# Two engines more in a weighted sum: ScalarE weighs and GpSimd adds every fourth tile, VectorE keeps three

## The chip, the cores and the metric

The kernel runs on one core of a Trainium2 chip. Its time is the device time of one execution in microseconds (us). Engines are named as in the profile: PE (TensorE), DVE (VectorE), ACT (ScalarE), POOL (GpSimd) and SP (SyncE, which here only issues DMAs). Each follows its own list of instructions in order; they wait for each other through semaphores.

## What is computed

The reference is a small transformer on an input of 4 x 512 tokens with 256 features: attention, a mixture of experts, a second attention, the same mixture of experts again, each on a normalised input and added to it. The change is in the last step of the second mixture. Cut to that:

```python
_, idx = jax.lax.top_k(scores + expert_bias, K)          # K = 4 of 32 experts
topv = jnp.take_along_axis(scores, idx, axis=1)
topv = topv / (topv.sum(axis=-1, keepdims=True) + 1e-20)
out = sum_k topv[:, k] * clamped_swiglu(flat, expert idx[:, k])
return x + out + clamped_swiglu(flat, shared expert)
```

## The kernel before

The 2048 tokens are 16 tiles of 128, one token to a partition; `X` holds them in SBUF as 128 x 16 x 256 f32. Four tiles make a batch (`TJ` = 4, `NB` = 4, `NT` = 16).

`experts` is one mixture stage; it runs as stage "a" in the middle of the program and as stage "b" at its end. The tokens' rows were scattered by expert into `dispatched`. For 48 pairs of expert tiles, PE, ACT and DVE compute the expert's output, and POOL's `send_back` (L1996) stores each with an indirect DMA into `results`, where every token has K = 4 rows of 256 next to each other. In stage "a" the sum of these rows is made by the attention that follows (L1585, DVE, written out). In stage "b" `out` is given and `experts` makes it itself, after all indirect stores have landed.

That last sum is what this document is about. SP loads tile n's four rows, 128 x 1024 f32 or 512 KB, into one of eight buffers `yk[0..7]` (L2082; `yk[0..3]` lie in the memory of `xT_all`, `yk[4..7]` in that of `words`, and the profile calls them so). The first eight loads have no further wait. The next eight each wait until the tile that used the buffer is summed. `put(b)` (L2075) stores a batch of four tiles of `X` to `out` when they are summed; puts 0 and 1 stand in SP's list behind the fourth and the eighth load of the second round.

DVE does all the arithmetic: for each tile and each k it computes X = yk[:, k] * weight[:, n, k] + X in one SCALAR_TENSOR_TENSOR of 128x256 (L2370), 64 in all, in a loop of two rounds over eight tiles. Two tiles are interleaved, since each of a tile's four instructions needs the result of the one before (`part_sum`). ACT has nothing to do in this stage, and neither has POOL after its wait for the stores; POOL ends its block with a DRAIN (L1780) before the barrier of all engines.

Of the kernel before, what the change touches and what calls it, by code (L numbers as in the profile page):

```python
# [17 lines left out]
ALU = mybir.AluOpType  # L18
ACT = mybir.ActivationFunctionType
# [4 lines left out]
NB, T = 4, 512  # L24
TJ = T // P
NT = NB * TJ
# [4 lines left out]
E, I, K = 32, 128, 4  # L31
# [1732 lines left out]
def experts(nc, sb, xs_d, y_d, down_d, out, tag, r, arena, stage, xT_all=None):  # L1764
# [6 lines left out]
    X, ps, const, Wgu = sb["X"], sb["ps"], sb["const"], sb["Wgu"]  # L1771
# [3 lines left out]
    RING, BACK = 4, 8  # L1775
# [4 lines left out]
    with ExitStack() as ctx:  # L1780
# [3 lines left out]
        def sem(name):  # L1784
            sems.append(nc.alloc_semaphore(f"{name}_{tag}"))
            return sems[-1]

        rows, weight, count = r.rows, r.weight, r.count
# [28 lines left out]
        yk = [halves[q * 2 // BACK].rearrange("p (q k d) -> p q k d", k=K, d=D)[:, q % (BACK // 2)] for q in range(BACK)]  # L1817
# [20 lines left out]
            sem("t_gs"), sem("t_eq"), sem("t_dest"), sem("t_sum"), sem("t_int"), sem("t_in"), sem("t_to"))  # L1838
        back = [sem(f"back{k}") for k in range(BACK)]
        part_sum, summed, put_out = sem("part_sum"), sem("summed"), sem("put_out")  # L1840

        L_UP, L_TH, L_DOWN = 1, 2, 3
        STEPS = NPAIR + L_DOWN

        def at_step(p, lag):

            return [p - lag] if 0 <= p - lag < NPAIR else []
# [80 lines left out]
        def evac_y(act, p):  # L1928

            act.wait_ge(t_y_psum, p + 1)  # L1930
            if p >= RING:
                act.wait_ge(stored[p % RING], 32 * (p // RING))
            act.activation(ys[:, p % RING], p_y2[p % 2], ACT.Copy).then_inc(t_y, 1)  # L1933
# [124 lines left out]
        @block.sync  # L2058
        def _(sp):
            sp.dma_start(Wd[:, :, :], down_d).then_inc(wd_in, 16)  # L2060
            sp.wait_ge(plan_ready, 2)
            sp.wait_ge(r.sent, 16 * NT * K)
            for p in range(NPAIR):
                load_pair(sp, p)
            for q in range(RING):
                sp.wait_ge(stored[q], 32 * NPAIR // RING)
            if out is None:
                return
            y_v = y_d.rearrange("(t p k) d -> p t (k d)", p=P, k=K)
            out_v = out.rearrange("(t p) d -> p t d", p=P)  # L2070

            def put(b):

                sp.wait_ge(summed, TJ * (b + 1))
                sp.dma_start(out_v[:, TJ * b:TJ * (b + 1), :], X[:, TJ * b:TJ * (b + 1), :]).then_inc(put_out, 16)  # L2075

            for g in range(NT // BACK):
                for q in range(BACK):
                    if g >= 1:

                        sp.wait_ge(summed, BACK * (g - 1) + q + 1)
                    sp.dma_start(yk[q].rearrange("p (o k) d -> p o (k d)", o=1), y_v[:, BACK * g + q:BACK * g + q + 1, :]  # L2082
                                 ).then_inc(back[q], 16)
                    if g >= 1 and q % TJ == TJ - 1:
                        put((BACK * (g - 1) + q) // TJ)
            for b in range((NT - BACK) // TJ, NB):
                put(b)
            sp.wait_ge(put_out, 16 * NB)

        @block.gpsimd  # L2090
        def _(pool):
            pool.memset(ones[:, :], 1.0).then_inc(set_up, 1)
            pool.memset(one_e[:, :], 1.0).then_inc(set_up, 1)
            pool.wait_ge(set_up, 2)
            for k in range(SENT, NT * K):
                r.send(pool, k // (TJ * K), k % (TJ * K))
            for p in range(NPAIR):
                send_back(pool, p)
            for q in range(RING):
                pool.wait_ge(stored[q], 32 * NPAIR // RING)  # L2100

        @block.scalar
        def _(act):
            def sigmoid_shared(b):

                act.wait_ge(clipped, b + 1)
                act.activation(s_sg[:, :], s_gu[:, 0, :], ACT.Sigmoid).then_inc(sig_ready, 1)

            def keep_tiles(k):

                for i in range(TJ * k, TJ * k + TJ):
                    keep_tile(act, i)

            def score(q):

                r.exponent(act, q)
                r.logarithm(act, q)
                r.root(act, q)

            if stage == "a":  # L2120
                keep_tiles(0)
                r.deviation(act, 3)
                keep_tiles(1)
                score(2)
                r.take_ranks(act, 2)
                sigmoid_shared(0)
                keep_tiles(2)
                score(3)
                sigmoid_shared(1)
                r.take_ranks(act, 3)  # L2130
                keep_tiles(3)
            else:
                r.deviation(act, 3)
                r.take_ranks(act, 2)
                keep_tiles(0)
                sigmoid_shared(0)
                score(3)
                r.take_ranks(act, 3)
                sigmoid_shared(1)
            sigmoid_shared(2)  # L2140
            sigmoid_shared(3)
            for p in range(STEPS):
                for q in at_step(p, L_DOWN):
                    evac_hT(act, q)
                for q in at_step(p, 0):
                    evac_xT(act, q)
                for q in at_step(p, L_UP):
                    sigmoid(act, q)
                for q in at_step(p, L_DOWN):
                    evac_y(act, q)  # L2150

        @block.tensor
        def _(pe):
# [68 lines left out]
        def _(v):  # L2222
# [131 lines left out]

            if out is None:
                return
            with v.Fori(0, NT // BACK) as g:
                for pair in range(BACK // 2):
                    before = (K - 1) * (BACK * g + 2 * pair)
                    for k in range(K):  # L2360
                        for i in range(2):
                            q = 2 * pair + i
                            n = BACK * g + q
                            x = X[:, bass.ds(n, 1), :].rearrange("p o d -> p (o d)")
                            w = weight[:, bass.ds(n, 1), k:k + 1].rearrange("p o k -> p (o k)")
                            if k == 0:
                                v.wait_ge(back[q], 16 * (g + 1))
                            else:
                                v.wait_ge(part_sum, before + 2 * (k - 1) + i + 1)
                            v.scalar_tensor_tensor(out=x, in0=yk[q][:, k, :], scalar=w, in1=x, op0=ALU.mult, op1=ALU.add  # L2370
                                                   ).then_inc(summed if k == K - 1 else part_sum, 1)
            v.wait_ge(summed, NT)
    return sems + r.sems


# [73 lines left out]
```

## Time and profile before

| | us |
|---|---|
| median of three timed runs | 1321.33 |
| lowest and highest | 1315.98, 1324.23 |
| the profiled execution, whole | 1329.25 |
| its span, first to last instruction | 1327.5 |
| DVE busy in the span | 759.6 (57%) |
| PE busy in the span | 1023.5 (77%) |
| POOL busy in the span | 437.3 (33%) |
| ACT busy in the span | 571.5 (43%) |

The shares are means over very different stages. The stage with the change is the last 35 us of the span, so what matters is read there: which engine has no gap, which waits for what, and how full the DMA engines are. A row of the timeline gives the start in us from the span's beginning, the time it covers, the engine (with q where it is the engine's sequencer, as for a DMA issue), line, operation, what is written and read, the count of instructions merged, and in brackets idle time before it with what ended it.

### The profile page before, as it was taken

How to read it: one execution, taken by the hardware profiler on the slowest of the kernel's cores; microseconds unless marked ns; L12 is line 12 of the kernel's file. 1: busy time of each engine (PE TensorE's matmuls, PEld its weight loads, DVE VectorE, ACT ScalarE, POOL GpSimd, SP SyncE). 2: the span in 40 equal slices, each digit the busy share in tenths (PEclk: the TensorE clock that was granted, in tenths of full speed). 3: DMA queues.
4: the chain of work that ended last, by engine and by line, in shares of the span. 5: the costliest groups of instructions: out<-in, count | busy, mean ns of one | idle time of the engine just before them, and what ended most of it. 6: DMA issues, size and time to landing. Idle time of an engine off the chain costs nothing. (4 is left out here: it accounts for less than half of the span.)

```text
span 1327.5 us, 22821 instructions
## 1 busy us (share of the span) xinstructions
PE 1023.5 (77%) x6832; PEld 693.5 (52%) x6832; DVE 759.6 (57%) x2362; ACT 571.5 (43%) x1060; POOL 437.3 (33%) x469
## 2 busy tenths in 40 slices
PE   4798899988656799994566978959858566999970
PEld 2445455555343678883343544625635334878860
DVE  4646465564456466662595781462584373666647
ACT  2356554548341344452223715706437331444530
POOL 1312122121576155564400201102003563555550
PEclk8778787768767899997688998979977777999985
DMA  9999940014252344450700006000001343444418
GB/s 363 415 413 413 414 180 1 0 55 208 89 205 98 100 123 141 137 150 5 283 1 4 2 1 265 1 3 0 2 4 50 145 154 102 132 133 139 149 54 307
DMA packets 71731, 180.53 MB, mean 136 GB/s; under 512 B 12002, under 2 KB 41650, under 8 KB 70844
## 3 DMA queue, kind: packets, MB, share of 16 engines
q1 hardware_dynamic: 56264, 145.08, 30.1%
q0 software_dynamic: 15360, 34.13, 7.3%
q8 instruction: 55, 0.90, 0.3%
q14 instruction: 52, 0.43, 0.1%
HBM read 73.56 MB, written 113.97 MB: 141 GB/s over the span
## 5 line engine op out<-in xcount | busy, mean ns | idle before, releaser
L589 ACT ACTIVATE s_a_sb<-ps 128x1024 f32<-128x1024 f32 x96 | 84.4, 881 | 113.0 <-PE ps L808 112.9
L1996 POOL DMA_INDIRECT results<-rows_mix_a_sb,toi_mix_a_sb x96 | 94.7, 987 | 93.2 <-ACT rows_mix_a_sb L1933 74.3
L1996 POOL DMA_INDIRECT results<-words_sb,toi_mix_b_sb x96 | 95.5, 994 | 87.2 <-ACT words_sb L1933 69.4
L808 PE MATMUL ps<-qT_a_sb,kT_a_sb 32*128 32x256 f32 (+1 forms) x768 | 116.7, 430 | 9.6 <-ACT kT_a_sb L641 5.9
L1367 ACT ACTIVATE pr_b_sb<-ps 128x1024 f32<-128x1024 f32 x96 | 84.1, 882 | 62.0 <-PE ps L1529 51.0
L963 DVE TENSOR_TENSOR pr_a_sb<-s_a_sb 128x1024 f32<-128x1024 f32 x64 | 61.5, 961 | 85.0 <-POOL s_a_sb L546 81.5
L546 POOL TENSOR_SCALAR_AFFINE_SELECT s_a_sb<-s_a_sb 128x512 f32<-128x512 f32 x64 | 47.2, 739 | 190.5 <-ACT s_a_sb L589 190.5
L808 PEld LDWEIGHTS ps<-qT_a_sb,kT_a_sb 32*128 32x128 f32 x768 | 73.6, 223 | 54.0 <-issue 37.7
L1686 DVE TENSOR_REDUCE nm_b_sb<-ps 128x2 f32<-128x256 f32 (+3 forms) x128 | 94.6, 816 | 1.4 <-PE ps L1502 1.2
L1252 POOL TENSOR_TENSOR words_sb<-words_sb 128x512 f32<-128x512 f32 x16 | 19.0, 1187 | 229.4 <-ACT words_sb L1314 229.4
L1886 PE MATMUL ps<-Wgu_sb,xT_mix_a_sb 128*128 x384 | 93.3, 387 | 0.0
L390 POOL DMA_INDIRECT dispatched<-words_sb x64 | 63.3, 988 | 90.5 <-DVE words_sb L369 71.6
L1886 PE MATMUL ps<-Wgu_sb,xT_mix_b_sb 128*128 x384 | 92.7, 385 | 0.0
L1526 PE MATMUL ps<-st_b_sb 99*128 99x256 bf16 (+1 forms) x384 | 70.9, 279 | 21.2 <-DMA st_b_sb<-maxima 11.8
L1500 PE MATMUL ps<-st_b_sb 96*128 96x128 bf16 (+3 forms) x256 | 63.6, 309 | 21.7 <-DVE nm_b_sb L1686 15.1
L1886 PEld LDWEIGHTS ps<-Wgu_sb,xT_mix_a_sb 128*128 128x128 f32 x384 | 70.9, 195 | 8.0
L1886 PEld LDWEIGHTS ps<-Wgu_sb,xT_mix_b_sb 128*128 128x128 f32 x384 | 70.6, 194 | 7.8
L390 POOL DMA_INDIRECT dispatched<-rows_mix_a_sb,posi_mix_a_sb x64 | 64.5, 1008 | 26.1 <-issue 17.7
L1940 DVE TENSOR_SCALAR gu_mix_a_sb<-ps 128x512 f32<-128x512 f32 x48 | 33.2, 691 | 59.7 <-PE ps L1886 59.7
L1940 DVE TENSOR_SCALAR gu_mix_b_sb<-ps 128x512 f32<-128x512 f32 x48 | 33.2, 691 | 58.3 <-PE ps L1886 58.3
L1526 PEld LDWEIGHTS ps<-st_b_sb 99*128 99x128 bf16 x384 | 39.1, 106 | 47.5 <-issue 24.8
L823 PE MATMUL ps<-pr_a_sb,Vs_a_sb 128*32 128x256 f32 (+1 forms) x768 | 63.4, 407 | 0.0
(372 smaller groups left out, 2344.5 us busy)
## 6 DMA issues: line engine op xcount, KB each, us to landing
dispatched<-Wgu_sb SPq DMA_DIRECT2D x4, 16896.0 KB, 96.0
Wgu_sb<-gate_up SPq DMA_DIRECT2D x2, 8448.0 KB, 24.0
xs_mix_a_sb<-dispatched SPq DMA_DIRECT2D x96, 132.0 KB
xs_mix_b_sb<-dispatched SPq DMA_DIRECT2D x96, 132.0 KB
Wgu_sb<-results SPq DMA_DIRECT2D x8, 1024.0 KB, 14.6
Wd_mix_a_sb<-down SPq DMA_DIRECT2D x1, 4224.0 KB, 15.8
Wd_mix_b_sb<-down SPq DMA_DIRECT2D x1, 4224.0 KB
xT_all_sb<-results SPq DMA_DIRECT2D x8, 512.0 KB, 7.0
```

Of the source, the lines that this page charges most:

```text
L390: pool.indirect_dma_start(self.xs_d, bass.IndirectOffsetOnAxis(ap=self.posi[:, t, k:k + 1], axis=0), self.rows[:, t, :], None).then_inc(se ...
L589: act.activation(s2[:, u % 3, :, 0:w], scores[u % 2][:, :, 0:w], ACT.Square).then_inc(s_read, 1)
L808: mm = pe.matmul(scores[u % 2][:, i, 0:w], kT[r:r + 32, b % 2, chunk, i % 2, mt * P:(mt + 1) * P], qT[r:r + 32, b % 2, chunk, qc * 256 + o ...
L823: mm = pe.matmul(oacc[c % 2][32 * i:32 * i + 32, off:off + w], Vs[:, b % 2, mt, 4 * g + i, :], pr[:, u % 3, i, 0:w], start=(mt == 0), stop ...
L963: v.tensor_tensor(pr[:, u % 3, :, 0:w], s, s, ALU.mult).then_inc(pD_ready, 1)
L1367: act.activation(pr[:, (u - 1) % 3, :, 0:w], src, ACT.Exp).then_inc(p_ready, 1)
L1500: pe.matmul(ps[:, bank, 0:(j + 1) * P], st[0:KS, 0, h, j * P:(j + 1) * P], st[0:KS, 1, h, 0:(j + 1) * P], start=True, stop=False)
L1526: mm = pe.matmul(scores[(u - 1) % 2][:, i, 0:w], st[0:KR, 1, h, mt * P:(mt + 1) * P], st[0:KR, 0, h, qc * 256 + off:qc * 256 + off + w], s ...
L1686: v.tensor_reduce(nm[:, j, 2 * hp:2 * hp + 2], ps[:, bank:bank + 2, 0:(j + 1) * P], AX.X, ALU.max, negate=True).then_inc(m_read, 1)
L1886: mm = pe.matmul(p_gu[p % 2][:, i, :], xT[:, p % 2, i, c, :], up[i][c], start=(c == 0), stop=(c == 1))
L1940: v.tensor_scalar(gu[:, p % 2], p_gu[p % 2], CLIP, -CLIP, ALU.min, ALU.max).then_inc(t_clip, 1)
L1996: pool.indirect_dma_start(y_d, CLS(ap=toi[:, p % RING, i:i + 1], axis=0), ys[:, p % RING, i, :], None, bounds_check=NRES - 1, oob_is_err=F ...
```

## The change

In every batch the fourth tile (n = 4b + 3) leaves DVE. ACT multiplies each of its four rows by its weight in place (L2173 of the new kernel), and POOL adds them to `X` one after the other (L2113), each waiting for the weighed row and for its own last add. DVE's loop is replaced by code written out: three tiles are interleaved, 48 instructions in all (L2389). SP's loads and stores wait on `summed` for DVE's tiles and on `summed_pool` for the fourth.

```diff
             def put(b):
-                sp.wait_ge(summed, TJ * (b + 1))
+                sp.wait_ge(summed, (TJ - 1) * (b + 1))
+                sp.wait_ge(summed_pool, b + 1)
...
-                    if g >= 1:
-                        sp.wait_ge(summed, BACK * (g - 1) + q + 1)
+                    b, j = divmod(BACK * (g - 1) + q, TJ)
+                    if g >= 1 and j == TJ - 1:
+                        sp.wait_ge(summed_pool, b + 1)
+                    elif g >= 1:
+                        sp.wait_ge(summed, (TJ - 1) * b + j + 1)
...
+            for b in range(NB):
+                n = TJ * b + TJ - 1
+                for k in range(K):
+                    pool.wait_ge(weighed, K * b + k + 1)
+                    if k > 0:
+                        pool.wait_ge(part_pool, (K - 1) * b + k)
+                    pool.tensor_tensor(X[:, n, :], X[:, n, :], yk[n % BACK][:, k, :], ALU.add
+                                       ).then_inc(summed_pool if k == K - 1 else part_pool, 1)
...
+            for b in range(NB):
+                n = TJ * b + TJ - 1
+                act.wait_ge(back[n % BACK], 16 * (n // BACK + 1))
+                for k in range(K):
+                    y = yk[n % BACK][:, k, :]
+                    act.activation(y, y, ACT.Identity, scale=weight[:, n, k:k + 1]).then_inc(weighed, 1)
...
-            with v.Fori(0, NT // BACK) as g:
-                for pair in range(BACK // 2):
-                    before = (K - 1) * (BACK * g + 2 * pair)
-                    for k in range(K):
-                        for i in range(2):
...
+            D_T = TJ - 1
+            for b in range(NB):
+                for k in range(K):
+                    for j in range(D_T):
+                        n = TJ * b + j
+                        if k == 0:
+                            v.wait_ge(back[n % BACK], 16 * (n // BACK + 1))
+                        else:
+                            v.wait_ge(part_sum, (K - 1) * D_T * b + D_T * (k - 1) + j + 1)
+                        v.scalar_tensor_tensor(out=X[:, n, :], in0=yk[n % BACK][:, k, :], scalar=weight[:, n, k:k + 1],
+                                               in1=X[:, n, :], op0=ALU.mult, op1=ALU.add
+                                               ).then_inc(summed if k == K - 1 else part_sum, 1)
```

POOL's list at the end of the program before the change: the indirect stores to `results`, and then the end of the block.

```order
L2092 MEMSET ones_mix_b_sb 128x128
L2093 MEMSET one_e_mix_b_sb 128x32
L390 DMA dispatched<-words_sb 65536x264 x32
L1996 DMA results<-words_sb,toi_mix_b_sb 8192x256 x96
L1780 UNCONDITIONAL_BRANCH
```

And after it, with four adds for each batch (two of the four groups read `xT_all`, two `words`):

```order
L2097 MEMSET one_e_mix_b_sb 128x32
L390 DMA dispatched<-words_sb 65536x264 x32
L1997 DMA results<-words_sb,toi_mix_b_sb 8192x256 x96
L2113 TENSOR_TENSOR X_sb<-X_sb,xT_all_sb 128x256 x4
L2113 TENSOR_TENSOR X_sb<-X_sb,words_sb 128x256 x4
```

So the adds stand behind the last indirect store, and POOL's end of block stands behind the adds.

DVE's list at the end of the program, after the change: the last rows of the experts' work, and then the sum, twelve instructions to a batch; again the batches take their buffers from `xT_all` and from `words` in turn.

```order
L1946 TENSOR_TENSOR sg_mix_b_sb<-sg_mix_b_sb,gu_mix_b_sb 128x256
L1953 TENSOR_TENSOR h_mix_b_sb<-sg_mix_b_sb,gu_mix_b_sb 128x256
L1981 TENSOR_TENSOR tom_mix_b_sb<-tom_mix_b_sb,inside_mix_b_sb 128x2
L1989 TENSOR_TENSOR toi_mix_b_sb<-tom_mix_b_sb,beyond_mix_b_sb 128x2
L2389 SCALAR_TENSOR_TENSOR X_sb<-xT_all_sb,weight_sb,X_sb 128x256 x12
L2389 SCALAR_TENSOR_TENSOR X_sb<-words_sb,weight_sb,X_sb 128x256 x12
```

Before it, each of the loop's 32 summing instructions had register and wait instructions of the sequencer between it and the next, as in this piece of the loop's body (L2369 is the wait for the instruction two places earlier, L2370 the sum):

```order
L2369 REGISTER_ALU
L2370 ISA
L2370 SCALAR_TENSOR_TENSOR X_sb<-words_sb,weight_sb,X_sb 128x256
L2370 ISA
L2370 REGISTER_ALU
```

These sequencer instructions are gone, and a fourth of the summing instructions with them.

## Rows read from the trace of the kernel before

**Rows 1.** Timeline of the last 44 us, all engines, from POOL's last stores on.

```profile
1290.04 0.98 POOL L1996 DMA_INDIRECT results<-words_sb,toi_mix_b_sb  x1 [0.30 <-issue]
1292.19 1.76 SPq L2082 DMA_DIRECT2D xT_all_sb<-results  x4
1293.98 1.91 SPq L2082 DMA_DIRECT2D words_sb<-results  x4
1295.77 0.48 DVE L2370 SCALAR_TENSOR_TENSOR X_sb<-xT_all_sb,weight_sb,X_sb 128x256 f32 x1 [12.31 <-DMA xT_all_sb<-results]
...
1299.51 4.96 SPq L2082 DMA_DIRECT2D xT_all_sb<-results  x4
1301.18 2.86 DVE L2370 SCALAR_TENSOR_TENSOR X_sb<-xT_all_sb,weight_sb,X_sb 128x256 f32 x7 [0.73 <-DMA xT_all_sb<-results]
...
1316.85 6.42 DVE L2370 SCALAR_TENSOR_TENSOR X_sb<-words_sb,weight_sb,X_sb 128x256 f32 x16
```

**Rows 2.** L2370 from 1301.1 on (ns min/median/max), and DVE's timeline at 1299.9.

```profile
L2370 DVE SCALAR_TENSOR_TENSOR X_sb<-words_sb,weight_sb,X_sb x32: 476/478/482, 1304.0 to 1322.8; 128x256 f32 x32
L2370 DVE SCALAR_TENSOR_TENSOR X_sb<-xT_all_sb,weight_sb,X_sb x23: 476/480/485, 1301.2 to 1316.5; 128x256 f32 x23
...
1299.97 0.48 DVE L2370 SCALAR_TENSOR_TENSOR X_sb<-xT_all_sb,weight_sb,X_sb 128x256 f32 x1
```

**Rows 3.** Single transfers: issue by SP's timeline; KB and us to landing beneath each.

```profile
xT_all_sb<-results SPq DMA_DIRECT2D x1, 512.0 KB, 3.3
...
1293.04 0.43 SPq L2082 DMA_DIRECT2D xT_all_sb<-results  x1
xT_all_sb<-results SPq DMA_DIRECT2D x1, 512.0 KB, 6.7
...
1294.96 0.45 SPq L2082 DMA_DIRECT2D words_sb<-results  x1
words_sb<-results SPq DMA_DIRECT2D x1, 512.0 KB, 9.8
...
1299.51 0.32 SPq L2082 DMA_DIRECT2D xT_all_sb<-results  x1
xT_all_sb<-results SPq DMA_DIRECT2D x1, 512.0 KB, 7.8
...
1310.01 0.32 SPq L2082 DMA_DIRECT2D words_sb<-results  x1
words_sb<-results SPq DMA_DIRECT2D x1, 512.0 KB, 6.5
...
1323.30 0.37 SPq L2075 DMA_DIRECT2D out<-X_sb  x1
out<-X_sb SPq DMA_DIRECT2D x1, 512.0 KB, 2.9
```

**Rows 4.** Busy time by stretches; the last three are PE clock, DMA share, GB/s.

```profile
1302.00:1303.50 1.50, 0.00 (x0) 0.00 (x0) 1.50 (x5) 0.00 (x0) 0.00 (x0) 0.50 1.06 423
...
1317.00:1318.50 1.50, 0.00 (x0) 0.00 (x0) 1.50 (x5) 0.00 (x0) 0.00 (x0) 0.50 0.78 277
...
1321.50:1323.00 1.50, 0.00 (x0) 0.00 (x0) 1.50 (x5) 0.00 (x0) 0.00 (x0) 0.50 0.00 0
```

**Rows 5.** The same sum in the attention stage (L1585): timeline at 706 and 740; L1585 whole.

```profile
706.90 3.25 DVE L1585 SCALAR_TENSOR_TENSOR X_sb<-Wgu_sb,weight_sb,X_sb 128x256 f32<-128x256 f32 x8
...
740.06 4.16 DVE L1585 SCALAR_TENSOR_TENSOR X_sb<-Wgu_sb,weight_sb,X_sb 128x256 f32<-128x256 f32 x8
...
740.68 1.27 POOL L1252 TENSOR_TENSOR words_sb<-words_sb 128x512 f32<-128x512 f32 x1 [3.02 <-ACT words_sb L1314]
...
L1585 DVE SCALAR_TENSOR_TENSOR X_sb<-Wgu_sb,weight_sb,X_sb x64: 469/478/1383, 633.5 to 743.7; 128x256 f32<-128x256 f32 x64
```

**Rows 6.** Two-input instructions of POOL, and an ACT instruction of 256 words (ns min/median/max).

```profile
L1252 POOL TENSOR_TENSOR words_sb<-words_sb x16: 1154/1158/1417, 652.2 to 928.5; 128x512 f32<-128x512 f32 x16
...
L1259 POOL TENSOR_TENSOR words_sb<-words_sb x32: 662/669/804, 654.2 to 931.5; 128x256 bf16<-128x256 f32 x32
...
L1926 ACT ACTIVATE sg_mix_b_sb<-gu_mix_b_sb x48: 416/417/418, 1121.6 to 1281.9; 128x256 f32<-128x256 f32 x48
```

**Rows 7.** POOL's drains at the ends of blocks, and the indirect stores ahead of two.

```profile
L1780 POOLq DRAIN  x2: 7892/7894/7895, 619.7 to 1292.4; - x2
...
L1780 POOLq DRAIN  x1: 7892/7892/7892, 1292.4 to 1292.4; - x1
...
L407 POOLq DRAIN  x1: 17142/17142/17142, 343.1 to 343.1; - x1
...
L390 POOL DMA_INDIRECT dispatched<-rows_mix_a_sb,posi_mix_a_sb x11: 956/960/1452, 343.8 to 357.2; - x11
...
L1051 POOLq DRAIN  x1: 17957/17957/17957, 1037.1 to 1037.1; - x1
...
L390 POOL DMA_INDIRECT dispatched<-words_sb x13: 956/956/962, 1036.1 to 1051.3; - x13
```

## What it does to the time

> **What bounds the kernel now.** The change touches only the last stage, so I read the trace from its end. The order of work in the last 44 us [rows 1] shows POOL's last indirect store at 1290.04, eight loads of weighed-sum input issued by SyncE from 1292.19 on, and DVE alone from 1295.77. The summing instruction of L2370 runs in bursts with two short gaps until 1301.18, and without any gap after it: the 55 instructions left [rows 2] end at 1323.27 (16.85 + 6.42 in the last row of rows 1). The last store to `out` is issued at 1323.30 and lands 2.9 us later [rows 3], at 1326.20; the span ends at 1327.5. PE and ACT do nothing in this stage. So from 1301 on DVE is the bound, and the end follows it at a fixed distance of 4.2 us (1327.5 less 1323.3).
>
> The next limit is close behind. By stretches [rows 4] the DMA engines are full at about 400 GB/s until about 1319 and empty at 1320 to 1323. The 15th load is issued at 1310.01 and lands 6.5 us later, at 1316.5 [rows 3]; the 7th lands at 1294.96 + 9.8 = 1304.8 and the 9th at 1299.51 + 7.8 = 1307.3 [rows 3], which is 1.27 us for each of two transfers between. By that step the 8th lands at about 1306.0 and the 16th at about 1317.8. The loads are paced by bandwidth, and DVE reads the last four tiles only from 1316.85 on. A faster DVE could thus gain 2 to 3 us and no more.
>
> **The change, part by part.** *DVE.* 64 summing instructions become 48. Their pitch: eight of the same form (L1585, in an earlier stage, written out and not in a loop) take 3.25 us with 0.48 for one [rows 5], so (3.25 - 0.48)/7 = 0.396 us. In the loop of before sixteen take 6.42 [rows 1], or (6.42 - 0.48)/15 = 0.396. Loop registers and waits therefore cost nothing beside it, and dropping them saves nothing. Taken away are 16 x 0.396 = 6.3 us of DVE work.
>
> *Three interleaved tiles.* The first row of four now needs the third tile before anything else can follow. It lands at 1293.04 + 6.7 = 1299.74 [rows 3] and DVE used it at 1299.97 [rows 2]; I take 1300.0. In that order DVE has done 2 instructions by then, where before it had done 9 by 1301.18. From 1300.0 on 46 are left: 46 x 0.396 = 18.2 us, plus 0.08 for the longer last one.
>
> *POOL against DVE.* The 16 adds read two tiles in SBUF while DVE's instruction reads two as well. Eight summing instructions alone take 3.25 us; eight others, in which a POOL TENSOR_TENSOR of 128x512 runs, take 4.16 [rows 5]. One DVE instruction in them shows 1383 ns where the median is 478. The POOL instruction shows 1.27 there against a least time of 1.154. So they did not run side by side: DVE lost 0.91 us, which is the POOL time alone less 0.25. No row has a POOL add of 128x256 f32. A two-input POOL instruction of 256 words with bf16 output has 669 ns, one of 512 words f32 1158 [rows 6]; I take 0.65, since the word count is that of the first, and a DVE loss of 0.65 - 0.25 = 0.40 for each add. Sixteen adds: 6.4 us. The bounds are 0.55 for an add (loss 0.30, in all 4.8) and 1.15 (loss 0.90, in all 14.4). A loss of 0, if small adds slip through, is a rival below.
>
> The Trainium skill, page SBUF — State Buffer, section Who interferes with whom, says of this that a VectorE instruction with two SBUF inputs contends with a GpSimd instruction that reads SBUF, and that the loser waits for the whole instruction. The trace agrees, with its 0.91 us. The skill's page GPSIMD Engine Reference, section Performance versus the Vector engine, gives about 2.6 cycles an element for a two-input add; at its 1.2 GHz that is an estimate of 0.55 us for 256 words, and with it the sum would come out at no change.
>
> Every add meets a busy DVE, since DVE has no gap after 1300. So DVE ends at 1300.0 + 18.2 + 0.08 + 6.4 = 1324.7, against 1323.27: **+1.4 us**. What was taken from DVE is given back as waiting, and the late start is the rest.
>
> *ACT.* Four weighings of 256 words a batch, about 0.42 us each by the nearest row [rows 6], on an idle engine and no SBUF input shared with POOL or DVE; its own four follow each other faster than POOL can add. Only the first of each batch is ahead of an add. No new function table is in its order. Cost on the path: nothing. Without that cover it would be 0.42 us at the last batch.
>
> *POOL's chain.* Each add waits for the one before: about 0.65 + 0.15 us with the DVE instruction that slips between, 3.2 us a batch. The last batch starts at 1317.8 + 0.1 + 0.42, so about 1318.4, and ends at 1321.8, before DVE's 1324.7. It is not last.
>
> *SyncE.* The 9th load waited for a tile summed at 1299.5 and now waits for about 1304.5 (8 of the 46 instructions after 1300.0, 3.2 us, and three adds' losses, 1.2); it lands at the earliest 3.3 later [rows 3], at 1307.8, against 1307.3. The 12th load waits for POOL's last add of the batch, also about 1304.6. The first eight transfers keep the DMA engines full until 1306, so about half a microsecond of them is lost. DVE needs these tiles at about 1312, so this costs nothing. If DVE were not held up, it would be the next thing that is late. Stores stand behind loads in SyncE's order as before.
>
> The sum against the profiled execution: 1327.5 + 1.4 = 1328.9 us of span. That execution took 1329.25 us in all, and the three timed runs have a median of 1321.33; I lay the same +1.4 on the median: **1322.7 us**, a change of 0.1%.
>
> **The rivals.** (a) *POOL's closing drain becomes last.* In before POOL's drain after its last indirect store takes 7.892 us, 1292.4 to 1300.3, and nobody waits for it [rows 7]. The same 7.895 stands at the end of the earlier expert stage. Now the drain stands behind the adds. If its time is due when it is issued, it runs 1322.0 to 1329.9 and the barrier comes 2.3 us after SyncE's own end at about 1327.6: +3.7, 1325.0 us. For it: the same time twice. Against it: two other drains, issued before indirect stores that were still to run, end at 360.3 and 1055.1, within 3.1 and 3.8 us of the start of the last of these [rows 7], so the 7.9 may be work that the stores leave behind and that 30 us of summing hide.
>
> (b) *No blocking,* the other side. Were a 256-word add to pass DVE freely, DVE would follow the loads: the 15th tile at 1316.5, then ten instructions, end 1320.7. POOL's chain on the 16th tile then decides: 1318.4 + 4 x 0.65 + 3 x 0.1 = 1321.3, 2.0 before DVE's 1323.3 of now: span -2.0, **1319.3 us**. It holds where DVE's loss per add is below (1323.3 - 1318.4)/16 = 0.3 us (46 instructions alone end at 1300.0 + 18.3); at 0.3 it is a tie. Against it stand the two values of rows 5.
>
> (c) *Slow adds.* At 1.15 us an add DVE's end comes 8 us later than in my sum: +9.4, 1330.7 us. Only the 512-word row speaks for it.
>
> **How the numbers follow.** Chances: forecast 0.45, (a) 0.27, (b) 0.15, (c) 0.08, others 0.05. The three runs of before span 8.2 us, 5.4 below the median and 2.9 above it, and the profiled execution is 7.9 above; this is wider than all cases but (c), so the range is set by it around 1319.3 to 1325.0: 1315.5 to 1330. Faster or slower by over 1% (13 us, about what a measurement of this kernel can tell from no change) needs something beyond every case: faster 0.02, slower 0.03, within 1% 0.95.
>
> **What would show it.** Right: DVE's pitch stays 0.396 where no add runs, and is about 0.8 around each add, as one long DVE instruction; POOL's adds at 0.65 alone and up to 0.35 longer beside DVE; DVE busy without a gap from 1300 to about 1324.7; DMA engines idle in short stretches before the end; POOL's drain at the end short. Wrong: DVE's instructions all at 0.48 (b); POOL's drain of 7.9 us as the chain's last piece (a); adds over 1 us (c); or a gap in which DVE waits for a load after 1306, which I price at nothing.

## The result and the profile after

The changed kernel takes 1330.22 us (median of 18 runs), the kernel before 1321.96 (18 runs of its own): 1.007 of before, 95% interval 1.0043 to 1.0097. It is 0.7% slower, less than the 1% I had called the limit of what can be told, and told apart all the same, since there were more runs.

All times of the last stage are given from here on from the issue of its first load (1292.19 in [rows 1], 1291.54 after), which takes out what the rest of the program varies by. The stage lasted 1327.5 - 1292.19 = 35.3 us before and 1334.8 - 1291.54 = 43.2 after: +7.9 us, nearly the whole +8.3 of the medians.

The timeline of the changed kernel's last 44 us; it answers to [rows 1].

```profile
1291.54 1.76 SPq L2086 DMA_DIRECT2D xT_all_sb<-results  x4
...
1298.53 5.98 DVE L2389 SCALAR_TENSOR_TENSOR X_sb<-xT_all_sb,weight_sb,X_sb 128x256 f32<-128x256 f32 x10 [1.55 <-DMA xT_all_sb<-results]
...
1303.27 2.14 SPq L2086 DMA_DIRECT2D xT_all_sb<-results  x4
1304.43 6.72 DVE L2389 SCALAR_TENSOR_TENSOR X_sb<-words_sb,weight_sb,X_sb 128x256 f32<-128x256 f32 x12
...
1305.87 1.71 ACT L2173 ACTIVATE words_sb<-words_sb,weight_sb 128x256 f32<-128x256 f32 x4 [4.36 <-DMA words_sb<-results]
...
1317.72 4.83 DVE L2389 SCALAR_TENSOR_TENSOR X_sb<-words_sb,weight_sb,X_sb 128x256 f32<-128x256 f32 x12
1319.16 1.70 ACT L2173 ACTIVATE words_sb<-words_sb,weight_sb 128x256 f32<-128x256 f32 x4 [5.73 <-DMA words_sb<-results]
1319.75 5.99 POOL L2113 TENSOR_TENSOR X_sb<-X_sb,words_sb 128x256 f32<-128x256 f32 x4 [3.81 <-ACT words_sb L2173]
```

Twelve DVE instructions take 6.72 us beside four adds and 4.83 without. That is 0.47 us for each add. In the last batch it is the other way round: DVE's twelve run at full pace from 1317.72 on, and POOL's four adds take 5.99 us, to 1325.74.

The instructions by line (ns min/median/max) answer to [rows 2] and [rows 6]: the sums, the adds, and POOL's closing drain.

```profile
L2389 DVE SCALAR_TENSOR_TENSOR X_sb<-xT_all_sb,weight_sb,X_sb x24: 472/480/984, 1294.9 to 1317.3; 128x256 f32<-128x256 f32 x24
L2389 DVE SCALAR_TENSOR_TENSOR X_sb<-words_sb,weight_sb,X_sb x24: 472/473/948, 1304.4 to 1322.1; 128x256 f32<-128x256 f32 x24
...
L2113 POOL TENSOR_TENSOR X_sb<-X_sb,xT_all_sb x8: 723/728/1013, 1300.5 to 1315.2; 128x256 f32<-128x256 f32 x8
L2113 POOL TENSOR_TENSOR X_sb<-X_sb,words_sb x8: 721/725/3397, 1306.5 to 1325.0; 128x256 f32<-128x256 f32 x8
...
L1780 POOLq DRAIN  x1: 8669/8669/8669, 1325.0 to 1325.0; - x1
```

An add takes 0.72 us alone. One of them shows 3.40. The drain is issued at 1325.0 while the last add runs, and ends at 1333.7, 7.9 us after that add. In the kernel before it was over by 1300.3 [rows 7]. The stretches of the DMA engines (last two columns: share, GB/s) answer to [rows 4] and show a hole that was not there:

```profile
1301.50:1302.50 1.00, 0.00 (x0) 0.00 (x0) 1.00 (x2) 0.01 (x1) 0.86 (x2) 0.50 1.04 426
1302.50:1303.50 1.00, 0.00 (x0) 0.00 (x0) 1.00 (x2) 0.00 (x0) 0.86 (x2) 0.50 0.69 279
1303.50:1304.50 1.00, 0.00 (x0) 0.00 (x0) 1.00 (x3) 0.00 (x0) 0.33 (x1) 0.50 0.42 61
1304.50:1305.50 1.00, 0.00 (x0) 0.00 (x0) 1.00 (x4) 0.00 (x0) 0.00 (x0) 0.50 0.83 307
```

The ninth load is issued 11.7 us after the first, where it was 7.3. ACT starts on the eighth tile only when it has landed, at 1305.87, yet the engines carry next to nothing from 1303.5 to 1304.5: the first eight loads kept them full to about 12 us, some 2 us less than until the last of these tiles landed. The 16th tile is there at 27.6 (ACT's start at 1319.16), where the pace of before gave 25.6.

### The profile page after: what moved, and what is told of

Its sections match the earlier page's. It is cut to its first block and busy times, and to the rows that moved or that the text cites. A ratio compares the mean times of both kernels' runs of the same rounds, so it can differ in the third digit from the quotient of the medians.

```text
span 1334.8 us, 22717 instructions
## 1 busy us (share of the span) xinstructions
PE 1021.4 (77%) x6832; PEld 693.0 (52%) x6832; DVE 757.5 (57%) x2346; ACT 577.8 (43%) x1076; POOL 452.6 (34%) x485
## 5 line engine op out<-in xcount | busy, mean ns | idle before, releaser
L1941 DVE TENSOR_SCALAR gu_mix_a_sb<-ps 128x512 f32<-128x512 f32 x48 | 33.2, 691 | 59.3 <-PE ps L1887 59.3
L1941 DVE TENSOR_SCALAR gu_mix_b_sb<-ps 128x512 f32<-128x512 f32 x48 | 33.2, 691 | 57.7 <-PE ps L1887 57.7
```

Of the source, the lines that this page charges most:

```text
L1941: v.tensor_scalar(gu[:, p % 2], p_gu[p % 2], CLIP, -CLIP, ALU.min, ALU.max).then_inc(t_clip, 1)
```

## The experiments

A summary first, in us from the stage's first load; "drain" is the end of POOL's closing drain, and "-" stands where there are no adds or the trace shows no landing. Below, each with its text. Ratios are against executions of the kernel before from the same session, whose medians ran from 1315.96 to 1321.96 us. "POOL only writes", "four interleaved, DVE" and "pairs, POOL, drain first" were executed once each, so they have a trace and no ratio.

| kernel | DVE done | POOL's adds done | last store landed | drain | stage |
|---|---|---|---|---|---|
| before | 31.1 | - | 34.0 | 8.1 | 35.3 |
| changed | 31.0 | 34.2 | 37.2 | 42.1 | 43.2 |
| changed, again | 33.7 | 32.6 | 36.6 | 40.5 | 41.7 |
| before, with a late clear | 30.5 | - | 33.4 | 38.7 | 39.8 |
| changed, drain first | 34.4 | 33.7 | 37.3 | 33.8 | 38.6 |
| POOL only writes | 29.1 | 30.0 | 33.0 | 37.9 | 39.0 |
| three of four tiles | 29.0 | - | 31.9 | 8.1 | 33.2 |
| last batch on DVE | 33.1 | 27.3 | 36.0 | 35.2 | 37.3 |
| PE sums the fourth | 31.4 | - | 34.3 | 8.1 | 35.6 |
| four interleaved, DVE | 33.4 | - | 36.3 | 8.1 | 37.6 |
| pairs, POOL, drain first | 31.6 | 32.2 | 35.2 | 32.3 | 36.5 |
| pairs, PE | 29.3 | - | 32.3 | 8.1 | 33.6 |
| pairs, PE, more drains | 29.0 | - | 31.9 | 1.6 | 33.2 |
| before, with a middle drain | 30.3 | - | - | 3.2 | 34.5 |

Each row is one trace. Three rows have the sum of the kernel before unchanged (before, late clear, middle drain), and in them DVE is done at 31.1, 30.5 and 30.3 us. So 0.8 us is what one trace differs from another by itself, and a gain against the 35.3 us of before may be that much smaller than it looks. With POOL's adds the spread is wider: two traces of the same changed kernel have DVE done at 31.0 and 33.7.

### The changed kernel again

> The changed kernel once more, for a second trace of it. Theory: stage 43.3 us, POOL's closing drain ends 7.9 us after its last add, and 11 or more DVE instructions of 0.95 us. Open is the first add of the last batch, which took 3.4 us in the first trace, as DVE's instructions went past it one after the other. If that belongs to the order of the program it is above 3 us again; if it is chance, it is between 0.7 and 1.1 here and the last add ends 2.5 us earlier, with the stage at about 41.

Measured: 1.0098 of before (1.0054 to 1.0142), stage 41.7 us. The drain ends 7.9 us after the last add again, and 13 DVE instructions are long. The interval begins at 7.1 us, a little more than the 6.4 us that the stage lost in this trace; where the rest of the middle value of some 13 us lies was not found. The first add of the last batch took 0.80 us this time; but the first of the third batch took 3.06:

```profile
1299.51 4.82 DVE L2389 SCALAR_TENSOR_TENSOR X_sb<-xT_all_sb,weight_sb,X_sb 128x256 f32<-128x256 f32 x12
...
1302.27 5.69 POOL L2113 TENSOR_TENSOR X_sb<-X_sb,xT_all_sb 128x256 f32<-128x256 f32 x4 [4.94 <-ACT xT_all_sb L2173]
...
1307.38 6.32 DVE L2389 SCALAR_TENSOR_TENSOR X_sb<-words_sb,weight_sb,X_sb 128x256 f32<-128x256 f32 x10 [1.74 <-DMA words_sb<-results]
```

So one add in a run is passed by DVE instruction after instruction until DVE stops; in which batch is not fixed by the program. Here DVE had to wait 1.74 us for a load in the last batch, ran beside all four of its adds and ended behind them. The last add ended 1.6 us earlier than in the first trace, and so did the stage.

### A late clear on POOL in the kernel before

```diff
             for q in range(RING):
                 pool.wait_ge(stored[q], 32 * NPAIR // RING)
+            if out is None:
+                return
+            pool.wait_ge(summed, NT)
+            pool.memset(one_e[:, :], 1.0)
```

> The kernel of before, with one thing more: at the end of the last stage POOL waits until all 16 tiles are summed and then clears a small buffer that nobody reads (128x32). Nothing else moves, and the output is complete. The stage is measured from the issue of its first load to the end of the span: 35.3 us in the kernel before, 43.3 in the changed one. Theory D (POOL's closing drain takes 7.9 us from the end of POOL's last work whenever it is asked for, once indirect stores went before it): the drain starts at about the end of DVE's last sum and ends 7.9 later, some 5.0 us after SyncE's end, so the stage takes about 40.3 us. Rival D2 (the drain is long in the changed kernel because of the adds, or it is work that the stores leave behind and that is over after some 8 us): the drain takes under 0.3 us and the stage 35.3 us.

Measured: stage 39.8 us, with the whole kernel at 1.0006 of before (0.996 to 1.0051), too wide an interval to show 4.5 us. POOL's part in the trace:

```profile
1307.59 0.37 SPq L2075 DMA_DIRECT2D out<-X_sb  x1
1307.71 0.12 POOL L2104 MEMSET one_e_mix_b_sb<- 128x32 f32 x1 [31.79 <-DVE X_sb L2374]
...
L1780 POOLq DRAIN  x1: 8041/8041/8041, 1307.7 to 1307.7; - x1
```

Neither the adds nor any contention is needed: one instruction of 0.12 us, 30 us after the last indirect store, brings a drain of 7.9 us behind it. The drain's time is due when it is asked for. Theory D holds.

### The drain ahead of the adds

```diff
             if out is None:
                 return
+            pool.drain()
             for b in range(NB):
```

> The changed kernel with one instruction more: POOL drains right after its wait for the indirect stores, ahead of its adds. Theory D: this drain takes 7.9 us, from about 0.2 us after the first load's issue to 8.1 after it, and the first add is not due before 8.9; the closing drain then has nothing left and takes under 0.3 us. The stage takes 43.3 - 4.8 = 38.5 us: SyncE's store lands last again. Rival D2 (the adds make the closing drain long, or every closing drain has the 7.9 us): the last drain still takes 7.9 us and the stage 43.3.

```profile
L2107 POOLq DRAIN  x1: 7890/7890/7890, 1285.8 to 1285.8; - x1
...
L1780 POOLq DRAIN  x1: 827/827/827, 1318.7 to 1318.7; - x1
...
L2114 POOL TENSOR_TENSOR X_sb<-X_sb,xT_all_sb x8: 721/728/3570, 1295.1 to 1313.2; 128x256 f32<-128x256 f32 x8
```

The first drain takes 7.89 us where nobody waits. The last shows 0.83 us where under 0.3 was expected, since it is issued while the last add runs; it ends 0.07 us behind that add. The stage takes 38.6 us, as forecast, and the kernel 1.0018 of before (0.9977 to 1.006). One instruction gives back 3.1 to 4.6 us against the two traces of the changed kernel. What is left, 3.3 us over before, is not the drain. One add took 3.57 us here, and DVE waited for two loads in the last batch:

```profile
1311.98 0.48 DVE L2390 SCALAR_TENSOR_TENSOR X_sb<-words_sb,weight_sb,X_sb 128x256 f32<-128x256 f32 x1 [0.47 <-DMA words_sb<-results]
1314.17 5.95 DVE L2390 SCALAR_TENSOR_TENSOR X_sb<-words_sb,weight_sb,X_sb 128x256 f32<-128x256 f32 x10 [1.71 <-DMA words_sb<-results]
```

### POOL writes only

```diff
-                    pool.tensor_tensor(X[:, n, :], X[:, n, :], yk[n % BACK][:, k, :], ALU.add
-                                       ).then_inc(summed_pool if k == K - 1 else part_pool, 1)
+                    elif b > 0:
+                        pool.wait_ge(summed_pool, b)
+                    pool.memset(Wd[:, 0:3, 0:240], 0.0).then_inc(summed_pool if k == K - 1 else part_pool, 1)
```

> The changed kernel with POOL's 16 adds replaced by 16 instructions that only write: they clear 128x720 words of a buffer that nobody reads any more, about 0.73 us each by the rows for 64 and 960 words (0.204 and 0.916), behind the same waits. Every fourth tile is left without its experts' part. Theory L (POOL and DVE exclude each other while both read SBUF twice or at all): no DVE instruction above 0.49 us, pitch 0.396 throughout from the third tile's landing; POOL's at 0.73 in every batch, the last batch too; the stage takes about 39.5 us, with POOL's drain of 7.9 last. Rival L2 (any instruction of POOL holds DVE up): 11 or more DVE instructions of 0.95 us as in the changed kernel, and a stage of 42 to 43 us.

```profile
L2390 DVE SCALAR_TENSOR_TENSOR X_sb<-xT_all_sb,weight_sb,X_sb x24: 475/476/486, 1283.1 to 1301.6; 128x256 f32<-128x256 f32 x24
L2390 DVE SCALAR_TENSOR_TENSOR X_sb<-words_sb,weight_sb,X_sb x24: 475/479/486, 1290.7 to 1308.6; 128x256 f32<-128x256 f32 x24
...
L2115 POOL MEMSET Wd_mix_b_sb<- x16: 697/697/699, 1288.6 to 1309.3; 128x720 f32 x16
```

Sixteen POOL instructions of 0.70 us, and no DVE instruction above 0.486. POOL's being busy is thus not what holds DVE up; an instruction without inputs leaves it alone. The clears differ from the adds in more than the reads (another operation, another buffer), so that it is the reads is the nearest reading and not shown alone. The last store lands at 33.0 where it was 36.6 to 37.3 in the three traces with adds in the same places: the adds cost the stage 3.6 to 4.3 us. The stage's 39.0 us end with the drain.

### Three of four tiles

ACT's and POOL's lines are taken out, and SP waits for the fourth tile's load instead of its sum:

```diff
...
-                        sp.wait_ge(summed_pool, b + 1)
+                        sp.wait_ge(back[q], 16 * g)
...
```

> The changed kernel without the work of ACT and POOL on the fourth tile of each batch: the tile is loaded and stored, but its experts' part is left out. SyncE waits for its load instead of its sum. This is the most that an offload of a fourth could bring. Theory: DVE never holds up more than its own 48 instructions, loads set the pace; the 15th tile lands about 24.3 us after the first load's issue, ten instructions later DVE is done at 28.5, the store lands at 31.6 and the stage takes 32.8 us, 2.5 less than before. Rival (the later issue of the ninth load, about 11 instead of 7.3 us after the first, costs time in the loads): the DMA engines idle for over 0.5 us near 14 us, and the stage takes 34 us or more.

Measured: stage 33.2 us, DVE done at 29.0 (forecast 32.8 and 28.5), whole kernel 1.0019 of before (0.9974 to 1.0063). So with the fourth tile's sum for nothing, at most 2.1 us is to be won in this order of triples. DVE waits for loads 0.8 us before each of the last two tiles:

```profile
1298.62 0.49 DVE L2370 SCALAR_TENSOR_TENSOR X_sb<-words_sb,weight_sb,X_sb 128x256 f32<-128x256 f32 x1 [0.80 <-DMA words_sb<-results]
1299.90 4.05 DVE L2370 SCALAR_TENSOR_TENSOR X_sb<-words_sb,weight_sb,X_sb 128x256 f32<-128x256 f32 x10 [0.79 <-DMA words_sb<-results]
```

The ninth load, issued at 10.2, leaves only a shallow dip.

### Four interleaved, all on DVE

```diff
-            D_T = TJ - 1
+            D_T = TJ
...
```

with SP's and POOL's lines as before, and none of ACT's.

> All 64 sums on DVE, written out, four tiles interleaved: the change's new order without its new engines. Theory (order alone costs little): the fourth tile lands 8.7 us after the first load's issue and DVE has three instructions done by then; 61 more at 0.396 end at 9.0 + 24.2 + 0.1 = 33.2 us, against 31.1 before, and the stage takes 37.3 us. Rival (the written-out code without loop registers is faster, or the order is free): 35.5 us or less.

Measured: stage 37.6 us. The written-out order, without any new engine, costs 2.3 us. Most of it is DVE's late start, as expected: it has three instructions done when the fourth tile lands, and 61 x 0.396 us from there on end at 32.7, 1.6 us after the 31.1 of before. The rest comes with the loads. The ninth is issued at 12.5, and DVE waits for the 12th tile in the second round, a wait that the kernel of before did not have:

```profile
1298.70 5.23 DVE L2367 SCALAR_TENSOR_TENSOR X_sb<-xT_all_sb,weight_sb,X_sb 128x256 f32<-128x256 f32 x13 [0.51 <-DMA xT_all_sb<-results]
1303.86 6.54 DVE L2367 SCALAR_TENSOR_TENSOR X_sb<-words_sb,weight_sb,X_sb 128x256 f32<-128x256 f32 x16
```

### The last batch on DVE

```diff
-            for b in range(NB):
+            for b in range(NB - 1):
                 n = TJ * b + TJ - 1
```

on ACT and POOL, and four tiles in DVE's last batch.

> The changed kernel, but the last batch is all on DVE, four tiles interleaved; ACT and POOL help in the first three batches alone. POOL's last add is done some 25 us after the stage's first load, so its closing drain of 7.9 us ends at 33, before SyncE's store lands. Theory (the loss of the changed kernel is 4.8 us of late drain and 3.2 us of a late last sum, the latter from POOL's chain starved in the last batch): DVE has 50 instructions after the third tile and 12 adds beside them at 0.47 each, so it ends about 7.0 + 19.8 + 5.6 = 32.4 us after the first load's issue against 31.1 before, and the stage takes 36.6 us. Rival (DVE does not get back to the pace, as loads come late behind its waits): 38 us or more, with DVE idle for over 1 us before a load.

Measured: 1.0047 of before (1.0004 to 1.0091), stage 37.3 us. The drain is over at 35.2, before the store lands: as the theory has it. But DVE waits 0.62, 1.63 and 0.28 us for loads in the last batch, so the rival has a part too: 2.5 us of waiting for loads. POOL's first add of the third batch took 3.17 us, which shows in its four:

```profile
1309.19 6.00 POOL L2113 TENSOR_TENSOR X_sb<-X_sb,xT_all_sb 128x256 f32<-128x256 f32 x4 [4.43 <-ACT xT_all_sb L2173]
...
1312.39 0.48 DVE L2390 SCALAR_TENSOR_TENSOR X_sb<-words_sb,weight_sb,X_sb 128x256 f32<-128x256 f32 x1 [0.62 <-DMA words_sb<-results]
1314.50 0.96 DVE L2390 SCALAR_TENSOR_TENSOR X_sb<-words_sb,weight_sb,X_sb 128x256 f32<-128x256 f32 x1 [1.63 <-DMA words_sb<-results]
1315.74 5.23 DVE L2390 SCALAR_TENSOR_TENSOR X_sb<-words_sb,weight_sb,X_sb 128x256 f32<-128x256 f32 x13 [0.28 <-DMA words_sb<-results]
```

### PE sums the fourth tile

```diff
+            for b in range(NB):
+                n = TJ * b + TJ - 1
+                for k in range(K):
+                    pe.wait_ge(weighed, K * b + k + 1)
+                    mm = pe.matmul(p_sum[b], ident, yk[n % BACK][:, k, :], start=(k == 0), stop=(k == K - 1))
+                mm.then_inc(part_pool, 1)
...
```

DVE adds `p_sum[b]` to X behind the first row of the next batch.

> The fourth tile without POOL: ACT weighs its four rows as in the changed kernel, PE adds them in PSUM by four matmuls with the identity matrix, and DVE adds the PSUM sum to X with one instruction, in the batch after, the last one at the end. 52 DVE instructions. The result is complete. Theory L (only POOL's reads hold DVE up): no DVE instruction above 0.49 us; POOL's drain is over early as before; PE's four matmuls of 128x256 take 0.85 each at the lower clock, so the last sum is ready at the 16th landing + 0.1 + 0.5 + 3.4 + 0.2, about 30 us after the first load's issue if that tile lands at 25.7; DVE ends at 30.4 against 31.1 and the stage takes 34.6 us, 0.7 less than before. Rival (moving work off DVE brings nothing in any form, as the stage is set by loads and their late issue): 35.3 us or more.

Measured: 1.0005 of before (0.9949 to 1.0061), stage 35.6 us. No DVE instruction is above 0.485 us, as theory L says, but the stage is no shorter than before, which is the rival's number. The last batch from ACT's weighing to DVE's last addition:

```profile
1304.48 1.71 ACT L2165 ACTIVATE words_sb<-words_sb,weight_sb 128x256 f32<-128x256 f32 x4 [4.70 <-DMA words_sb<-results]
...
1305.04 2.54 PE L2241 MATMUL ps<-words_sb,const_sb 128*128 128x256 f32 x8 [2.63 <-ACT words_sb L2165]
1307.62 0.42 DVE L2386 TENSOR_TENSOR X_sb<-X_sb,ps 128x256 f32<-128x256 f32 x1
```

The 16th tile was there at 27.8, not 25.7. What follows took 3.6 us, not the 4.7 of the forecast, as PE's part took 2.54 instead of 3.4; so the late tile alone took the gain away. The order of three was kept here, and with it the late ninth load (10.5).

### Pairs again: with POOL, and with PE

```diff
-            for b in range(NB):
+            mine = [n for n in range(NT) if n % TJ != TJ - 1]
+            for i in range(0, len(mine), 2):
                 for k in range(K):
-                    for j in range(D_T):
-                        n = TJ * b + j
+                    for m in range(2):
+                        n = mine[i + m]
...
```

This is DVE's loop on the twelve tiles it keeps, with POOL on the fourth tile and the drain first:

> The changed kernel with POOL's drain ahead of its adds and with DVE's twelve-tile share in pairs instead of triples; POOL keeps the fourth tiles. Against the version with the drain ahead and triples (stage 38.6 us) this moves the release of buffers alone. Theory: the ninth load is issued at about 7.3 instead of 12.2 us, the DMA engines have no idle stretch near 12 us, the loads land 1 to 2 us earlier, and DVE, still held up by 16 adds, ends its 48 instructions at about 33: the stage takes 37 us. Rival (release does not matter while POOL holds DVE up, since DVE is then the bound in any case): 38.3 us or more.

Measured: stage 36.5 us against 38.6, with the ninth load at 7.0. The last store lands at 35.2, against 36.6 to 37.3 in the three traces with triples and adds, so pairs are worth 1.4 to 2.1 us even while POOL holds DVE up. That the earlier release of buffers is the cause fits the waits (DVE waited for one load late in the stage, 0.22 us against 2.18), but with one trace it is not shown beyond doubt. One add was passed by 14 DVE instructions here:

```profile
L2114 POOL TENSOR_TENSOR X_sb<-X_sb,xT_all_sb x8: 728/730/6205, 1299.4 to 1318.6; 128x256 f32<-128x256 f32 x8
```

With PE on the first tile of each batch (n = 4b), POOL idle, and DVE on the other twelve in pairs:

> A version meant to beat both. PE sums the first tile of each batch instead of the fourth (ACT weighs it, four identity products in PSUM, one DVE instruction adds it), and DVE takes the other twelve in pairs, as the kernel of before does, so that buffers come free early; POOL does nothing. The result is complete. Theory (what is lost in the changed kernel beside drain and blocking is the late release of buffers by the interleave of three, which leaves the DMA engines idle at 11 to 14 us after the first load): the ninth load is issued before 8 us, the 16th tile lands at 25.6 as before, DVE's last pair ends at 28.6 against 31.1 before, and the stage takes 32.8 us, 2.5 less than before. Rival (the order is free and loads are simply late by chance): the 16th tile lands at 26.5 or later again and the stage takes 34 us or more.

Measured: 0.9947 of before (0.9911 to 0.9983), stage 33.6 us. The trace's part of this is 1.7 us, 0.13%, or 0.9 us against the shortest trace of an unchanged sum. The interval begins at 2.2 us, so the executions gained more than the trace explains. The last batch:

```profile
1301.27 3.78 PE L2241 MATMUL ps<-words_sb,const_sb 128*128 128x256 f32 x8 [4.43 <-ACT words_sb L2165]
1301.97 0.48 DVE L2396 SCALAR_TENSOR_TENSOR X_sb<-words_sb,weight_sb,X_sb 128x256 f32<-128x256 f32 x1 [1.52 <-DMA words_sb<-results]
...
1305.09 0.42 DVE L2386 TENSOR_TENSOR X_sb<-X_sb,ps 128x256 f32<-128x256 f32 x1 [0.26 <-PE ps L2241]
1305.43 3.25 DVE L2396 SCALAR_TENSOR_TENSOR X_sb<-words_sb,weight_sb,X_sb 128x256 f32<-128x256 f32 x8
```

DVE now waits 1.52 us for a load in the last batch. It waits 0.26 us more for PE's eight passes, and its last eight instructions start at 26.1 us.

### What the drain depends on

```diff
             for p in range(NPAIR):
                 send_back(pool, p)
+                if p == 29:
+                    pool.drain()
```

in the kernel before.

> The kernel of before with a drain of POOL more in the middle of each expert stage, after the stores of pair 30 of 48; nothing else changes. It asks what the 7.9 us of the closing drain depend on. In the earlier expert stage that drain has nobody to hide it. If its length grows with the number of indirect stores since the last drain, the middle drain takes some 5 us and the closing ones 2 to 3 us, and the earlier stage ends up to 5 us sooner. If it is a fixed price once there was any store since the last drain, the middle and the closing drains take 7.9 us each; the stores behind the middle one are held up and the kernel is 0 to 8 us slower for each stage.

```profile
L1780 POOLq DRAIN  x2: 2987/2988/2989, 624.3 to 1293.1; - x2
...
L2100 POOLq DRAIN  x2: 9552/10142/10731, 558.6 to 1228.4; - x2
```

The theory of a length that grows holds for the closing drains, and the middle ones came out at neither expectation. The closing drains fell from 7.89 to 2.99 us with 36 stores behind the last drain instead of 96. But the middle ones, 9.6 and 10.7 us with the stores still to run in them, held up the experts: from its first store at 454.0 to its last at 621.9 the earlier stage took 167.9 us, not 162.1, and the kernel 1.0047 of before (1.0004 to 1.009).

With pairs and PE, and a drain behind each eighth pair:

> The version with PE's sums and DVE's pairs, and beside it five drains of POOL in each expert stage, after the stores of pairs 8, 16, 24, 32 and 40 of 48. The run with one drain in the middle showed 3.0 us for a closing drain with 36 stores since the last one, against 7.9 with 96. Theory (the length grows with the stores since the last drain, and short ones fit between the stores, since POOL is idle for some 0.7 us in each pair): each drain behind 16 stores takes about 1.4 us, nothing of the experts' pace is lost, the closing drain of the earlier stage takes 1.4 instead of 7.9 us, and the kernel is 6 us faster than the version without them, some 8 us or 0.6% faster than before. Rival (each drain has a fixed part that holds up the stores, which the experts then wait for): the earlier stage's stores end 3 us or more later, and the kernel is no faster than the version without the drains, 0.995 of before.

The earlier stage's stores before, then this kernel's, its closing drains, and the first load of the attention that follows:

```profile
L1996 POOL DMA_INDIRECT results<-rows_mix_a_sb,toi_mix_a_sb x96: 977/978/1215, 455.2 to 617.3; - x96
...
L1209 SPq DMA_DIRECT2D Wgu_sb<-results x8: 386/508/2741, 628.7 to 635.9; - x8
```

```profile
L1999 POOL DMA_INDIRECT results<-rows_mix_a_sb,toi_mix_a_sb x96: 977/980/1277, 448.8 to 612.8; - x96
...
L2106 POOLq DRAIN  x10: 3984/4176/7434, 474.1 to 1249.8; - x10
...
L1780 POOLq DRAIN  x2: 1351/1352/1353, 615.2 to 1277.4; - x2
...
L1209 SPq DMA_DIRECT2D Wgu_sb<-results x8: 385/496/2762, 617.7 to 624.9; - x8
```

The closing drain is as forecast. The extra ones are not: they take 4.0 to 7.4 us each where 1.4 was expected, with stores still to run in them. From the first store to the attention's first load it is 628.7 - 455.2 = 173.5 us before and 168.9 here: 4.6 us gained, with 1.9 of the 6.5 us of drain given back in the stores. The timed ratio is 0.997 (0.9934 to 1.0007); it does not tell this kernel from the one without the extra drains (0.9947) or clearly from before. What the extra drains bring to the whole kernel stays open; in the trace it is there.

## Why the prediction was wrong, point by point

**The case.** I gave 0.45 to "blocking, with the drain hidden" and 0.27 to rival (a), the drain at the end. Rival (a) is what happened. My argument against it, that the 7.9 us might be work the stores leave behind and the sums hide, fell with the late clear: 30 us later the drain was as long. I priced the rival at 2.3 us over the forecast, since I took SyncE's end as 1327.6 and the adds' end as 1321.8; the drain itself was sized right. It outlasted the last store's landing by 4.9 and 3.9 us in the two traces, as the adds ended late.

**POOL's chain, "It is not last".** This step failed. I had the last batch's adds end at 29.6 us (1321.8), and they ended at 34.2 and 32.6. Two terms of it were wrong. The 16th tile came at 27.6 and 28.6 instead of 25.6, and a waiting add can be passed: the 3.40 us one lost 2.7 us while six DVE instructions went by. ACT's first weighing took 0.51 us and not 0.42, a small part. I had counted on POOL getting in between any two, from the two cases in [rows 5].

**SyncE, "so this costs nothing".** This step failed too, and I had seen its cause. I had the ninth load at 12.3 us (1304.5), and it came at 11.7; but I priced the hole at half a microsecond of the DMA engines with slack behind. I had the engines full until the eighth tile landed, near 1306 or 13.8 us, and they ran dry at about 12. The hole was over a microsecond deep, and the 16th tile came 2 to 3 us late. In the first trace only POOL's last batch paid for that, as DVE had no gap behind the third tile; in the second trace, and with the drain first, DVE waited 2.2 us for tiles in the last batch too. Pairs take back 1.4 to 2.1 us, one trace against three. How much of the 16th tile's delay is the hole, and how much the later loads' own waits, was not separated.

**"POOL against DVE."** The mechanism held, the size was a little low: 0.47 us of DVE for each add, not 0.40, as an add takes 0.72 and not 0.65; the difference is still 0.25. Twelve adds paid it in one trace and 13 DVE instructions were lengthened in the other; not all 16, as some were passed and some met a gap. The clears, which read nothing, held up no DVE instruction. The page SBUF — State Buffer of the Trainium skill, section Who interferes with whom, draws just that line, an instruction that reads against one that only writes, and the runs agree with it: 0.95 us against 0.48.

**"DVE."** The pitch of 0.396 and no gain from dropping the loop's registers held. DVE ended at 31.0 and 33.7 us; I had said 32.5.

**The sum.** +1.4 us forecast, +7.9 and +6.4 in the two traces, +8.3 in the medians. Of the 7.9 in the first trace, 3.2 are the later last store (37.2 against 34.0) and the other 4.7 the drain behind it. The time, 1330.22, lies just above my range, which held the drain by itself (1325.0) but not the drain together with late adds. The range's other fault is its middle: with (a) at the 4 to 5 us that the traces show and the late loads at 2, the sum would have been near 1329.

## What to carry to other kernels

An idle engine is not free to take: ask first what stands at the end of its list. Here a drain of POOL, hidden under 30 us of other work, became the end of the program because something was put ahead of it; a drain of its own, issued where nobody waits, takes that back. The work moved from DVE to POOL returned as waiting: each add beside a busy DVE cost it 0.47 us and saved it 0.396. PE with PSUM had no such price, with no DVE instruction above 0.49 us. And how many tiles are interleaved also sets when buffers come free and when DVE can start: here it was worth some 2 us, as much as leaving out the fourth tile's sum.

## What I had not expected of the hardware

POOL's drain grows with the indirect stores to `results` issued since the drain before: 1.35 us for 16, 2.99 for 36 and 7.89 for 96, about 0.082 us for each, also 30 us after the last of them. It does not count every indirect store: in the kernel before, 50 of those to `dispatched` precede the 96 in stage "a" and 32 in stage "b", and both closing drains take 7.89 us. Why these leave nothing to the drain was not found. And a POOL add that waits for DVE is not always let in at the next instruction: in each of the five traces with adds (the changed one twice, drain first, last batch on DVE, pairs with POOL), one first add of a batch was passed by 6 to 14 DVE instructions and took 3.1 to 6.2 us instead of 0.72, until DVE paused, while the others got in within 0.3 us. What decides it was not found.
